# Context attention in a two-layer decoder: scores from x and the product of kv with its own transpose

### What is the reference?

```python
def _L0_xattn_ref(p, k_v, W_k, b_k, ln_gamma, ln_beta):
    kv = k_v @ W_k.T + b_k                              # 256 x 64
    out = jnp.einsum('bij,bjd->bid', p, kv)             # p is x after the first attention, 256 x 256
    sim = jnp.einsum('bid,bjd->bij', out, kv) * 256 ** (-0.5)
    mu = jnp.mean(sim, axis=-1, keepdims=True)
    var = jnp.var(sim, axis=-1, keepdims=True)
    sim = (sim - mu) * jax.lax.rsqrt(var + 1e-6) * ln_gamma + ln_beta
    return jax.nn.softmax(sim, axis=-1)
```

### What was edited?

kv times its own transpose, `kvkv` (256 x 256), is made from `kvT` two steps after it, copied with the scale, and the scores are x times `kvkv`. The product `ctx` of x with kv, its copy `oT`, the product `kv` in its other layout and its bias go. `kvT` is made two steps earlier. The steps that follow the scores, and the feed-forward of every batch, come two steps earlier (`TAIL = SH - 2`), and so do the projections and the start of the wide heads.

```diff
+TAIL = SH - 2
...
-        WIDE_AT = 67 + SH
-        WIDE_FROM = 83 + SH
-        WIDE_READY = 89 + SH
+        WIDE_AT = 67 + TAIL
+        WIDE_FROM = 83 + TAIL
+        WIDE_READY = 89 + TAIL
...
-        LAST_AT = {0: 50 + SH, 4: 20 + SH}
+        LAST_AT = {0: 50 + TAIL, 4: 20 + SH}
...
-                if o == 18:
+                if o == 16:
                     if b == 0:
                         pe.wait_ge(ld["ctx"], 16)
                     bank, n = take("kvT", b)
                     pe.matmul(bank[0:L, 0:S], wk[:, :], cx[:, bs], start=True, stop=True).then_inc(gfull[n], 1)
-                    bank, n = take("kv", b)
-                    for q in range(2):
-                        a = pe.matmul(bank[:, q * L:(q + 1) * L], cx[:, b * S + q * P:b * S + (q + 1) * P], wk[:, :],
-                                      start=True, stop=True)
+                if o == 18:
+                    result(pe, "kvT", b)
+                    bank, n = take("kvkv", b)
+                    for c in range(C):
+                        a = pe.matmul(bank[:, c * S:(c + 1) * S], kvT[:, c * P:(c + 1) * P], kvT[:, :], start=True, stop=True)
                     a.then_inc(gfull[n], 1)
...
                 if o == 22:
                     result(pe, "x1T", b)
-                    result(pe, "kv", b)
-                    bank, n = take("ctx", b)
-                    for c in range(C):
-                        a = pe.matmul(bank[0:L, 0:S], kv[:, c, :], XT[:, c, bs], start=c == 0, stop=c == 1)
-                    a.then_inc(gfull[n], 1)
-                if o == 24:
-                    result(pe, "ctx", b)
-                    result(pe, "kvT", b)
+                    result(pe, "kvkv", b)
                     bank, n = take("sim", b)
                     for q in range(2):
-                        a = pe.matmul(bank[:, q * D:(q + 1) * D], oT[:, q * P:(q + 1) * P], kvT[:, :], start=True, stop=True)
+                        for c in range(C):
+                            a = pe.matmul(bank[:, q * D:(q + 1) * D], XT[:, c, b * S + q * P:b * S + (q + 1) * P], kvkv[:, c, :],
+                                          start=c == 0, stop=c == 1)
                     a.then_inc(gfull[n], 1)
...
-                        feed_forward(b, o - SH)
+                        feed_forward(b, o - TAIL)
...
-                if o == 19:
+                if o == 17:
...
                     act.activation(kvT[:, :], bank[0:L, 0:S], ACT.Identity, bias=bk[:, 0:1]).then_inc(gread[n], 1)
+                if o == 19:
+                    if b > 0:
+                        full(act, "sim", b - 1)
+                    bank, n = full(act, "kvkv", b)
+                    act.activation(kvkv[:, :, :], bank[:, :].rearrange("p (c s) -> p c s", c=C), ACT.Copy,
+                                   scale=D ** -0.5).then_inc(gread[n], 1)
                 if o == 23:
-                    bank, n = full(act, "ctx", b)
-                    act.activation(oT[:, :], bank[0:L, 0:S], ACT.Copy, scale=D ** -0.5).then_inc(gread[n], 1)
-                if o == 25:
...
                     act.activation(z[:, :, :], bank[:, :].rearrange("p (t d) -> p t d", t=2), ACT.Copy).then_inc(gread[n], 1)
...
-                if o == 19:
-                    if b > 0:
-                        full(dve, "ctx", b - 1)
-                    bank, n = full(dve, "kv", b)
-                    dve.tensor_tensor(kv[:, :, :], bank[:, 0:2 * L].rearrange("p (t d) -> p t d", d=L),
-                                      bkb[:, :].unsqueeze(1).broadcast_to([P, 2, L]), ALU.add).then_inc(gread[n], 1)
                 if o == 21:
                     copy_xT(b, "x1T", b)
-                if o == 26:
+                if o == 24:
                     result(dve, "sim", b)
```

More of the change, by code:

```diff
@@ L140, in build @@
         bk = sb("bk", [L, 1])
-        bkb = sb("bkb", [P, L])
         gam = sb("gam", [P, D])
@@ L144, in build @@
         kvT = sb("kvT", [L, S])
-        kv = sb("kv", [P, 2, L])
-        oT = sb("oT", [L, S])
+        kvkv = sb("kvkv", [P, 2, S])
         z = sb("z", [P, 2, D])
@@ L1109, in _ @@
             load(bk[:, :], t["bk"].rearrange("(l o) -> l o", o=1), "a0")
-            load(bkb[:, :], t["bk"].partition_broadcast(P), "x1")
             load(gam[:, :], t["gamma"].partition_broadcast(P), "x1")
@@ L1250, in background @@
                                            ALU.add).then_inc(x_biased, 1)
-                    if sub == 0 and o == 52 + SH and stop > 3:
+                    if sub == 0 and o == 52 + TAIL and stop > 3:
                         low_activations(0, b, xt_wide)
@@ L1258, in background @@
                     if sub == 0 and stop > 1:
-                        if o == 26:
+                        if o == 24:
                             pool.wait_ge(x1_step, 8 * b + 3)
                             pool.tensor_tensor(xrs[:, :], xve[:, :], mhalf[:, 0:2], ALU.pow).then_inc(x1_rstd, 1)
-                        if o == 29:
+                        if o == 27:
                             ln_root(1, b)
                     if sub == 0 and stop > 2:
-                        if o == 31:
+                        if o == 29:
                             pool.wait_ge(f_step, 10 * b + 3)
                             pool.tensor_tensor(frs[:, :], fve[:, :], mhalf[:, 0:2], ALU.pow).then_inc(f_rstd, 1)
-                        if o == 48:
+                        if o == 46:
                             ln_root(2, b)
@@ L1428, in gated_softmax @@
                     if b > 0:
-                        full(act, "sim", b - 1)
+                        full(act, "kvkv", b - 1)
                     bank, n = full(act, "kvT", b)
                     act.activation(kvT[:, :], bank[0:L, 0:S], ACT.Identity, bias=bk[:, 0:1]).then_inc(gread[n], 1)
+                if o == 19:
[4 more added lines that the diff above has]
+                                   scale=D ** -0.5).then_inc(gread[n], 1)
                 if o == 23:
-                    bank, n = full(act, "ctx", b)
-                    act.activation(oT[:, :], bank[0:L, 0:S], ACT.Copy, scale=D ** -0.5).then_inc(gread[n], 1)
-                if o == 25:
                     if b > 0:
@@ L1439, in gated_softmax @@
                     act.activation(z[:, :, :], bank[:, :].rearrange("p (t d) -> p t d", t=2), ACT.Copy).then_inc(gread[n], 1)
-                if o == 28:
+                if o == 26:
                     act.wait_ge(x1_step, 8 * b + 6)
@@ L1721, in add_out @@
                     dve.wait_ge(ld["a0"], 64)
-                    dve.wait_ge(ld["x1"], 48)
+                    dve.wait_ge(ld["x1"], 32)
                 bank, n = full(dve, "out", sub, b)
@@ L1778, in gated_softmax @@
                     dve.tensor_scalar(xve[:, :], xmv[:, :, 1], EPS_X, None, ALU.add).then_inc(x1_step, 1)
-                if o == 27:
+                if o == 25:
                     dve.wait_ge(x1_rstd, b + 1)
@@ L1801, in gated_softmax @@
                     ln_stats(1, b)
-                if o == 30:
+                if o == 28:
                     ln_apply(1, b)
@@ L1908, in background @@
                     if sub == 0 and stop > 2:
-                        feed_forward(b, o)
+                        feed_forward(b, o + SH - TAIL)
                 if sub == 4 and stop > 5 and s == 56 + SH:
```

### Where does the old version spend its time?

How to read it: one execution, slowest core, us unless ns; L and a number is a source line. 1 busy time by engine, 2 the same in 40 slices (tenths; PEclk the granted TensorE clock), 3 DMA queues, 4 the chain that set the end, 5 groups by cost and what they waited for, 6 DMA issues and landing times. The chain is left out here.

```text
span 785.9 us, 13140 instructions
## 1 busy us (share of the span) xinstructions
PE 686.7 (87%) x4597; PEld 535.5 (68%) x4638; DVE 446.5 (57%) x971; ACT 280.2 (36%) x639; POOL 190.8 (24%) x226
## 2 busy tenths in 40 slices
PE   8789997777789899999999997779988899999992
PEld 6446654455457798898898796744555588888882
DVE  1233677676765644564554455335552377777777
ACT  3023645753423533361362242012344522222220
POOL 4011002211110522350251232040010223433421
PEclk9989999898999999999999999889998999999998
DMA  6996700011120001011020020272430001111101
GB/s 197 207 312 162 185 16 1 1 42 40 41 74 1 28 11 34 1 40 33 1 77 0 0 43 16 65 202 42 82 83 2 1 22 40 40 60 40 44 16 53
DMA packets 36894, 46.27 MB, mean 59 GB/s; under 512 B 4336, under 2 KB 28784, under 8 KB 36848
## 3 DMA queue, kind: packets, MB, share of 16 engines
q1 hardware_dynamic: 36336, 45.52, 21.4%
q10 hardware_dynamic: 512, 0.13, 0.1%
HBM read 31.81 MB, written 13.63 MB: 58 GB/s over the span
## 5 line engine op out<-in xcount | busy, mean ns | idle before, releaser
L1643 DVE TENSOR_REDUCE nmx<-pS 128x4 f32<-128x1024 f32 (+1 forms) x48 | 58.8, 1224 | 91.0 <-PE pS L531 91.0
L1356 ACT ACTIVATE pbuf<-pTO 128x1024 f32<-128x1024 f32 x48 | 49.2, 1024 | 109.6 <-PE pTO L551 109.6
L1193 POOL TENSOR_TENSOR pbuf<-pbuf,rinv 128x512 f32<-128x512 f32 x48 | 49.9, 1040 | 150.7 <-DVE rinv L1686 150.7
L1346 ACT ACTIVATE pbuf<-pS,nmax 128x128 f32<-128x128 f32 (+1 forms) x128 | 52.4, 418 | 93.4 <-DVE nmax L1680 93.2
L1199 POOL TENSOR_TENSOR rstd<-veps,mhalf 128x2 f32<-128x2 f32 x24 | 16.7, 697 | 207.5 <-DVE veps L1708 207.5
L963 PEld LDWEIGHTS pG<-wr,hid 128*128 128x128 f32 x408 | 53.3, 191 | 5.0 <-issue 2.5
L1476 ACT ACTIVATE sg<-pS 128x512 f32<-128x512 f32 x34 | 20.3, 597 | 101.8 <-PE pTO L770 52.6
L963 PE MATMUL pG<-wr,hid 128*128 128x256 f32 x408 | 54.4, 283 | 2.2 <-DVE X L2059 2.2
L2059 DVE SCALAR_TENSOR_TENSOR X<-pG,cwe,X 128x256 f32<-128x256 f32 x136 | 56.2, 477 | 0.0
L916 PE MATMUL pG<-stk,qr 128*128 128x512 f32 x192 | 51.6, 407 | 4.4 <-DVE prT L1859 2.2
L770 PE MATMUL pS<-XTr,wr 128*128 128x512 f32 x204 | 53.0, 395 | 1.6 <-DVE pr L1877 1.6
(11 more groups left out here) (203 smaller groups left out, 1419.9 us busy)
## 6 DMA issues: line engine op xcount, KB each, us to landing
stk<-qk_stacks SPq DMA_DIRECT2D x64, 192.0 KB, 4.4
wqkv<-in_wexp SPq DMA_DIRECT2D x17, 384.0 KB, 3.1
qk_stacks<-kr SPq DMA_DIRECT2D x8, 512.0 KB, 3.1
qk_stacks<-qr SPq DMA_DIRECT2D x8, 512.0 KB, 5.2
ww<-in_wwide SPq DMA_DIRECT2D x8, 512.0 KB, 3.6
qk_stacks<-kr SPq DMA_DIRECT2D x8, 256.0 KB, 2.2
qk_stacks<-qr SPq DMA_DIRECT2D x8, 256.0 KB, 4.4
X<-in_x SPq DMA_DIRECT2D x4, 256.0 KB, 3.0
```

Source lines behind the costliest of these rows:

```text
L1193: pool.tensor_tensor(v, v, rinv[:, u % N_P, 0:n].unsqueeze(2).broadcast_to(list(v.shape)), ALU.mult).then_inc(normed.sem, 1)
L1346: e = act.activation(dst[:, h, :], src[:, h, :], ACT.Exp, bias=nmax[:, u % N_P, h:h + 1], accum_out=rsum[:, u % N_P, h:h + 1])
L1356: act.activation(pexp[:, n % N_E, :, :], pTT[:, :, :], ACT.Exp).then_inc(n_exp.sem, 1)
L1643: dve.reduce_max(dst, pSS[:, :, :].rearrange("p e (h k) -> p e h k", h=4 if kind == "first" else 2), AX.X, negate=True).then_inc(n_max.sem, 1)
```

### How fast was the old version?

| what | value |
|---|---|
| time, median of 3 runs | 792.59 us (792.54 to 796.57) |
| time of the profiled execution | 787.92 us |
| its span in the profile | 785.9 us |
| PE busy | 686.7 us (87%) |
| DVE busy | 446.5 us (57%) |
| ACT busy | 280.2 us (36%) |
| POOL busy | 190.8 us (24%) |

### What was predicted before the run?

Up to the wide attention, the in-order schedule was taken to bound the kernel, ending in the last batch's chain. 792.6 us less 3.4 for earlier scores, with the quantization's two effects about equal, gave 789.0 us, range 784.5 to 793.5.

### What happened to the run time?

Change in run time: +0.62%.

The kernel with the change is 0.6% slower: 796.99 us (median of 20 runs, 794.89 to 802.16) against 793.44 us (20 runs, 790.32 to 798.22). The ratio is 1.0062, with a 95% interval of 1.0041 to 1.0082. The profiled executions are further apart, spans of 794.8 and 785.9 us, because the one of before was among the fastest of its kind (787.92 us); the two traces show where time can go, and the runs how much of it goes on average.

What follows compares the result with a forecast made beforehand.

Steps and rivals of the forecast that it cites:

- what the earlier feed-forwards meet: Each batch's feed-forward comes two steps earlier against the next batch's attention; its quantization then falls near the residual add.
- nothing from the first three batches except by their order: Batches before the last: no gain or loss expected other than by order, since TensorE's total work hardly changes.
- the last batch's chain: After the last narrow head, layer norm, gated softmax and feed-forward set the path; ending sooner starts the wide heads sooner.
- The scores could start where the product with kv did: Last batch: scores start where ctx did (199.60), so z could start near 201.7 instead of 205.13, 3.4 us sooner.
- The scores cost 1.97 us: New scores cost what the output projection of the same shape costs, 1.97 us against ctx's 1.05.
- TensorE's total work hardly changes: All batches: kv with itself costs like the old scores (1.13 us) and runs off the chain; total work about the same.
- The quantization leaves one place and fills another: It held VectorE ahead of the x copy (195.35 to 198.77), now comes near the residual add; effects about equal.
- The strongest way to slower: Quantization, some 3.4 us, lands unhidden ahead of residual adds of batches 1 to 3: 10.2 us more, less 3.4, 799.4 us.

### Why was the prediction wrong?

The measured time lies above the range of 784.5 to 793.5 us, on the side to which the prediction gave a chance of 0.12.

**The step that failed** is the one on what the earlier feed-forwards meet. The prediction expected nothing from the first three batches except by their order, took the place that the quantization frees on VectorE and the place that it fills as about equal, and had no term for TensorE's clock. The runs showed in its place a mean granted clock of 0.939 instead of 0.949, which is worth 6.0 us. A second step failed too: the last batch's chain did not bring the wide heads forward where it was made 3.5 us shorter; they began 0.9 us later behind its output projection.

**The main cause is TensorE's clock, lowered by the new steps.** Over all runs the change's mean granted clock is 0.939, that of the kernel before 0.949. A linear fit over 113 runs of eight kernels gives 6.1 us for each 0.01 of mean clock; by it this costs 6.0 us. What the fit leaves for the rest of the change is a gain of 1.1 us (standard error 0.6 us); the two add up to the 5.0 us between the means (797.9 and 792.9 us) by the way the fit is made. In one trace of each kernel, up to the first wide score, TensorE was idle for 45.1 us before and 45.9 us after, but at half clock for 34 us before and 61 us after, and its busy time grew by 10.5 us. That it is the steps and not the arithmetic was shown from both sides: with the new product but the old steps the kernel took 790.9 us (ratio 0.9992, clock 0.950), with the old product but the new steps 801.6 us (ratio 1.0114, clock 0.938). That the clock is a cause and not only a companion of longer waits is borne out by adding work: with 21 filler matmuls among the narrow heads the changed kernel's clock rose to 0.951 and its time fell from 797.0 to 794.1 us, while TensorE's longest waits in the trace stayed (4.1, 3.3, 3.1 and 2.5 us without, 3.9, 3.3, 3.1 and 2.5 us with the fillers). The evidence of this is not beyond doubt: the intervals of the two ratios to the kernel before, 1.0041 to 1.0082 and 0.9993 to 1.0048, still touch, and with 42 fillers the clock rose no further (0.950), the fillers cost 7.0 us at equal clock, and the kernel took 798.4 us.

**Where the clock is lost.** In the piece of the span between the 13th exponential and the last batch's output projection, where feed-forwards run beside the next batches' narrow heads, the four profiled kernels with the new steps (with and without fillers) have clocks of 0.81 to 0.88 and lengths of 95 to 99 us, the four with the old steps there 0.89 to 0.94 and 82 to 88 us. The lengths hold more than the clock: in the change some 6 us of feed-forward matmuls moved from the tail into this piece. In the change, TensorE waits there once 4.08 us for the quantized activations. Timeline of after (start us, us, engine, line, operation, out<-in, shapes; in brackets the idle time before, and what ended it):

```profile
123.63 0.69 DVE L1818 TENSOR_REDUCE amax<-xn 128x2 f32<-128x512 f32 x1
...
123.82 0.66 PE L584 MATMUL pG<-ident,ou 128*128 128x128 f32 x4
...
124.70 0.69 DVE L1724 TENSOR_TENSOR X<-pG,X 128x512 f32<-128x512 f32 x1
...
126.57 1.22 DVE L1640 TENSOR_REDUCE nmx<-pS 128x4 f32<-128x1024 f32 x1
...
127.70 1.36 DVE L1829 TENSOR_SCALAR xn<-xn,fsc 128x256 f32<-128x256 f32 x2
...
129.10 0.43 DVE L1832 TENSOR_SCALAR xn<-xn 128x512 f32<-128x512 f32 x1
...
129.58 1.11 PE L639 MATMUL pG<-ident,xn 128*128 128x128 f32 x4 [4.08 <-DVE xn L1832]
```

VectorE is in the quantization (line 1818), does the next batch's residual add, the statistics of its layer norm and a maximum of the heads in between, and only then ends it. Behind this wait the clock is at half (granted clock 0.50 from 129.5 to 130.8 us): four matmuls of 128x128 take 1.11 us there, against 0.66 us ahead of it (123.82). But this wait is not what all low clocks share. The kernel with the new product and the old steps also had one wait of 3.98 us in this piece, for the normalized x, and kept its mean clock at 0.950; the one with the old product and the new steps had a clock of 0.81 in this piece with no wait longer than 2.54 us, and waited 1.70 us for the quantized activations. Which of the waits lowers the clock stays open. On the page TensorE: Matmul & The Clock Gate of the Trainium skill, the section A second HAM failure mode: psum-queue depth-cycling tells of a kernel in which frequent short idle times between groups of matmuls made the clock swing between its levels. The traces agree with that only in part: the piece with a clock of 0.81 and no wait above 2.54 us fits it, the half clock behind the change's wait of 4.08 us does not.

Point by point:

- *What bounds the kernel: the last batch's chain, step by step.* This failed. Where only the last batch got the two steps less, the copy of its scores started 2.9 us after the x copy's start instead of 6.4, and the wide heads still began 71.7 us after its output projection, against 70.8 before. VectorE now reached batch 2's first feed-forward product only behind the last batch's softmax normalization, 9.5 us after the copy of the scores instead of 2.2; that this is what took the gain away is read from the trace and was not tested apart.
- *The scores could start where the product with kv did, 3.4 us sooner.* Not in the change: another batch's down projection, 2.76 us, moved in between, and from the start of the x copy to the start of the copy of the scores the chain became 0.6 us shorter.
- *The scores cost 1.97 us; TensorE's total work hardly changes.* The cost was right, 1.89 us, and the new product with the old steps took 790.9 us, the time of before (ratio 0.9992). TensorE's busy time grew all the same, by 11 us in the trace, through the clock.
- *The quantization leaves one place and fills another, about equal.* This is the step that was mis-sized most. The tail became 5.5 us shorter in the trace, of which 4.6 us are feed-forward matmuls that moved ahead of it, and the piece ahead of it became 13.1 us longer, of which 6.0 us are such matmuls. The sum had no term for TensorE's clock at all, although the windows of before showed it at 0.93 to 0.94 in these pieces.
- *The strongest way to slower* was named as this quantization ahead of the residual adds, at 799.4 us. That the time came within 2.4 us of this number is luck. The quantization does run ahead of the residual add there, and TensorE waits 4.08 us for it once, but its idle time in all grew by only 0.9 us: the price was paid in clock, and the mean clock was as low, 0.938, with the old product and the new steps, where it waited only 1.70 us for the quantization.

### What carries over to other kernels?

In a schedule of fixed steps, work that is taken out of a chain moves everything behind it onto other work; look at what the moved work meets, and not only at the chain that became shorter. Where TensorE's granted clock is below 1 in the stretch that a change touches, give the clock a term of its own in the sum, and compare mean clock and time over many runs before blaming waits. When a stretch of half clock is suspected, a few filler matmuls test it: if added work makes the kernel faster, it was the clock. They should be few: here 21 cost 4.0 us at equal clock and 42 cost 7.0 us, and the clock was 0.951 and 0.950.

### What did the runs show of the hardware?

One and the same program had a mean granted clock between 0.941 and 0.958 from run to run (29 runs of before), and times from 787.7 to 797.6 us. The time goes with the clock, by 6.4 us for each 0.01 in these runs, and the spread of 9.9 us is about twice what the change costs. And with 21 added matmuls, which cost 4.0 us at equal clock, the changed kernel was 3.5 us faster in the mean, at a mean clock of 0.951 instead of 0.939.
